# Two products in a row for each expert of a first layer, in place of folded weights

## The diff under test

The folds go, and with them the high and low parts of the folded weights and of the tile's turned rows. Each expert's `Wi`, which lies transposed in memory, is turned back by four transposes (`turn_w`, in the third batch). In a block a step `inner` multiplies a tile with two experts' `Wi` in float32, ScalarE copies the product, and `mix` multiplies that with the two experts' `Wo` in float32. ScalarE's copy per fold stays as one per turned expert; VectorE's subtractions for the low parts go. All eight `WiT` have a place of their own and are loaded in two parts, the `Wo` in two further parts. The fifth set's values move from the fourth batch's fillers to the third's; half of the eighth set's keys moves from the sixth to the seventh.

```diff
-               2: both("keys", 4) + [("fold", e) for e in range(E // 2)] + [("split_weights", 1, 1), ("pair_queries", 1)] + [("fold", e) for e in range(E // 2, E)],
-               3: both("values", 4) + both("keys", 5),
+               2: both("keys", 4) + [("pair_queries", 1)] + [("turn_w", e) for e in range(E)] + [("split_weights", 1, 1)] + both("values", 4),
+               3: both("keys", 5),
                4: both("values", 5) + both("keys", 6),
-               5: both("values", 6) + both("keys", 7),
-               6: both("values", 7) + [("load_w2",)]}
+               5: both("values", 6) + [("keys", 7, 0)],
+               6: [("keys", 7, 1)] + both("values", 7) + [("load_w2",)]}
...
+LOAD_WI_AT = 14.5
+LOAD_WO_AT = [17.5, 19.5]
...
-    steps = [[("project_out", 0, one), ("stats", 1, one)], [("norm", 1, one)], [("turn_x", 1, one)], [("parts_xT", t), ("route", 0, one)],
-             [("gates", 0, one)]]
-    steps += [[("mix", t, c)] for c in range(E // 2)]
+    steps = [[("project_out", 0, one), ("stats", 1, one)], [("norm", 1, one)], [("turn_x", 1, one)], [("route", 0, one), ("inner", t, 0)],
+             [("gates", 0, one), ("inner", t, 1)]]
+    steps += [[("mix", t, c)] + [("inner", t, c + 2)] * (c + 2 < E // 2) for c in range(E // 2)]
...
-                    for e in range(4):
-                        load_expert(e)
+                    load_wi(0)
+                elif kind == "load_wi":
+                    load_wi(step[1])
+                elif kind == "load_wo":
+
+                    if step[1] == 0:
+                        wait_relative_out(sp)
+                    for e in range(step[1] * E // 2, (step[1] + 1) * E // 2):
+                        sp.dma_start(wo[e][:, :, :], chunked(io["L0_Wo"][e])).then_inc(wo_loaded, 16)
...
-                            mm = pe.matmul(to[:, half * D:(half + 1) * D], wi[e % 4][:, c, half * P:(half + 1) * P],
-                                           wo[e % 4][:, c, :], start=(c == 0), stop=(c == KC - 1))
+                            mm = pe.transpose(to[:, half * D + c * P:half * D + (c + 1) * P], wiT[e][:, c, half * P:(half + 1) * P],
+                                              const[:, C_IDENT:C_IDENT + P])
...
+                elif kind == "inner":
...
+                    for i in range(2):
+                        for half in range(KC):
+                            at = (i * KC + half) * P
+                            for c in range(KC):
+                                mm = pe.matmul(to[:, at:at + P], wi[2 * ch + i][:, c, half * P:(half + 1) * P], xT[1][:, c, t * P:(t + 1) * P],
+                                               start=(c == 0), stop=(c == KC - 1))
...
-                    terms = [(xT_high, folded_high), (xT_high, folded_low), (xT_low, folded_high)]
-                    for c in range(KC):
-                        for i, (rows, w) in enumerate(terms):
-                            mm = pe.matmul(to[:, :], rows[:, c, t * P:(t + 1) * P], w[:, c, ch * L:(ch + 1) * L],
-                                           start=(c + i == 0), stop=(c == KC - 1 and i == len(terms) - 1))
+                    wait_drained(pe, ("inner", t, ch))
+                    wait_free(pe, step)
+                    for i in range(2):
+                        for c in range(KC):
+                            mm = pe.matmul(to[:, i * D:(i + 1) * D], inner[ch % 2][:, i, c, :], wo[2 * ch + i][:, c, :],
+                                           start=(c == 0), stop=(c == KC - 1))
...
+                    act.activation(inner[ch % 2][:, :, :, :].rearrange("p e c n -> p (e c n)"), psum(step)[:, :], ACT.Copy)\
+                       .then_inc(drains(step), 1)
...
-                    dve.tensor_tensor(folded_low[:, :, at], psum(step)[:, :].rearrange("p (c n) -> p c n", c=KC),
-                                      folded_high[:, :, at].bitcast(F32), ALU.subtract).then_inc(drains(step), 1)
...
-                    dve.tensor_tensor(xT_low[:, :, at], xT[1][:, :, at], xT_high[:, :, at].bitcast(F32), ALU.subtract).then_inc(xT_split, 1)
```

More of the change, by code:

```diff
@@ L112, in schedule @@
     beside[SPLIT_3_AT] += [("split_context", 3)]
+    beside[LOAD_WI_AT] += [("load_wi", 1)]
+    for part, at in enumerate(LOAD_WO_AT):
+        beside[at] += [("load_wo", part)]
     beside[FIRST_BLOCK[1]] += [("load_late",)]
@@ L233 @@
 GROUPS = {"relative_group": "relative", "scores_group": "scores"}
-FILLS = {"positions": "project", "keys": "project", "values": "project", "fold": "project", "queries": "turned",
+FILLS = {"positions": "project", "keys": "project", "values": "project", "turn_w": "project", "inner": "project", "queries": "turned",
          "project_out": "project", "project_a": "project", "turn_x": "project", "turn_a": "project", "qkv": "project",
@@ L326, in program @@
         at_fold = top[0]
-        wi = [place(f"wi{i}", [P, KC, D]) for i in range(4)]
-        wo = [place(f"wo{i}", [P, KC, D]) for i in range(4)]
+        wiT = [place(f"wiT{e}", [P, KC, D]) for e in range(E)]
         at_wk = top[0]
@@ L369, in program @@
         rk_pairs = place("rk_pairs", [P, KC, D], at=at_turned + 10240)
-        folded_high = place("folded_high", [P, KC, E * D], F32R, at=at_positions)
-        folded_low = place("folded_low", [P, KC, E * D], F32R, at=at_rel)
+        wi = [place(f"wi{e}", [P, KC, D], at=at_positions + 2048 * e) for e in range(E)]
+        wo = [place(f"wo{e}", [P, KC, D], at=at_rel + 2048 * e) for e in range(E)]
         mask_i = place("mask_i", [P, B, L], I32, at=at_fold)
         mask_f = place("mask_f", [P, B, L], at=at_fold)
-        xT_high = place("xT_high", [P, KC, T], F32R, at=at_fold + 8 * 1024)
-        xT_low = place("xT_low", [P, KC, T], F32R, at=at_fold + 10 * 1024)
+        inner = [place(f"inner{i}", [P, 2, KC, P], at=at_fold + (8 + 2 * i) * 1024) for i in range(2)]
         win = place("win", [P, KC, 3 * D], at=at_skew)
@@ L421, in program @@
         ctx_loaded, biases_loaded = sems("ctx_loaded", B), sem("biases_loaded")
-        wio_loaded = sems("wio_loaded", 4)
+        wiT_loaded, wo_loaded = sems("wiT_loaded", 2), sem("wo_loaded")
         mask_loaded, mask_ready = sem("mask_loaded"), sem("mask_ready")
@@ L439, in program @@
         ctx_high_ready, ctx_split = sem("ctx_high_ready"), sem("ctx_split")
-        xT_high_ready, xT_split, fold_high_ready = map(sem, ["xT_high_ready", "xT_split", "fold_high_ready"])
         dve_step, pool_step = sem("dve_step"), sem("pool_step")
@@ L539, in _, with load_wi @@
             write_negs(range(SETS))
-            def load_expert(e):
-                sp.dma_start(wi[e % 4][:, :, :], chunked(io["L0_WiT"][e])).then_inc(wio_loaded[e % 4], 16)
-                sp.dma_start(wo[e % 4][:, :, :], chunked(io["L0_Wo"][e])).then_inc(wio_loaded[e % 4], 16)
+            def load_wi(part):
+                for e in range(part * E // 2, (part + 1) * E // 2):
+                    sp.dma_start(wiT[e][:, :, :], chunked(io["L0_WiT"][e])).then_inc(wiT_loaded[part], 16)
             for step in STEPS:
@@ L566, in _ @@
                     sp.dma_start(wv[:, :, :], chunked(io["L1_WvT"])).then_inc(wv_loaded[1], 16)
[L567 to L572, removed]
+                elif kind == "turn_w":
+                    if step[1] == E - 1:
                         wait_filled(sp, step)
@@ L777, in _ @@
                                                start=(c + i == 0), stop=(c == KC - 1 and i == len(terms) - 1))
-                elif kind == "fold":
+                elif kind == "turn_w":
                     e = step[1]
-                    pe.wait_ge(wio_loaded[e % 4], 32 * (e // 4 + 1))
+                    pe.wait_ge(wiT_loaded[2 * e // E], 16 * E // 2)
                     wait_free(pe, step)
@@ L831, in _ @@
                                            start=(c == 0), stop=(c == KC - 1))
+                elif kind == "inner":
+                    t, ch = step[1:]
+                    if ch == 0:
+                        wait_drained(pe, ("turn_x", 1, (t,)))
+                        wait_drained(pe, ("turn_w", E - 2))
+                        wait_drained(pe, ("turn_w", E - 1))
+                    wait_free(pe, step)
[5 more added lines that the diff above has]
+                                               start=(c == 0), stop=(c == KC - 1))
                 elif kind == "mix":
@@ L834, in _ @@
                     if ch == 0:
-                        pe.wait_ge(xT_split, t + 1)
-                        wait_drained(pe, ("fold", E - 2))
-                        wait_drained(pe, ("fold", E - 1))
+                        pe.wait_ge(wo_loaded, 16 * E)
+                    wait_drained(pe, ("inner", t, ch))
                     wait_free(pe, step)
-                    terms = [(xT_high, folded_high), (xT_high, folded_low), (xT_low, folded_high)]
-                    for c in range(KC):
-                        for i, (rows, w) in enumerate(terms):
-                            mm = pe.matmul(to[:, :], rows[:, c, t * P:(t + 1) * P], w[:, c, ch * L:(ch + 1) * L],
```

(22 more changed lines are left out.)

## What the kernel has to compute

```python
x = x + tanh(g_xattn[0]) * L0_xattn(layernorm(x), ctx, ctx, ...)   # relative positions, causal
x = x + tanh(g_ffn[0])   * L0_ffn(layernorm(x), Wr, Wi, Wo)
x = x + tanh(g_xattn[1]) * L1_xattn(layernorm(x), ctx, ctx, mask, ...)
x = x + tanh(g_ffn[1])   * L1_ffn(layernorm(x), ...)

def L0_ffn(x, Wr, Wi, Wo):            # E = 8 experts, the 2 best per token, widths 256
    probs = softmax(xf @ Wr); topk_p, topk_i = top_k(probs, 2)
    hmix[t, k] = xf[t] @ Wi[topk_i[t, k]]        # no nonlinearity in between
    o[t, k]    = hmix[t, k] @ Wo[topk_i[t, k]]
    return sum(o * topk_p, over k)
```

## The kernel as it stood

| What | Value |
|---|---|
| time, median of 3 | 284.66 us (283.4 to 285.04) |
| the profiled execution | 286.52 us; span of its slowest core 284.7 us |
| spans of the 8 cores | 274.4 to 284.7 us |
| mean granted TensorE clock, by core | 0.952 to 0.981 |
| busy: TensorE, its weight loads, VectorE, ScalarE | 249.9, 204.2, 176.2, 157.7 us |
| chain that ended last, by engine | PE 49%, DVE 19%, ACT 9%, DMA 8%, issue 8% |
| folds on TensorE (L784), 64 instructions | 17.2 us |
| mixes on TensorE (L842), 48 instructions | 19.5 us |
| loads of `wi` and `wo`, 8 each, 256 KB each | 5.8 and 7.0 us from issue to landing |

### Its profile

How to read it: one execution, slowest core, us unless ns; L and a number is a source line. 1 busy time by engine, 2 the same in 40 slices (tenths; PEclk the granted TensorE clock), 3 DMA queues, 4 the chain that set the end, 5 groups by cost and what they waited for, 6 DMA issues and landing times.

```text
span 284.7 us, 6024 instructions; the slowest of 8 cores (274.4 to 284.7 us)
## 1 busy us (share of the span) xinstructions
PE 249.9 (88%) x2194; PEld 204.2 (72%) x2194; DVE 176.2 (62%) x475; ACT 157.7 (55%) x327; POOL 24.5 (9%) x39
## 2 busy tenths in 40 slices
PE   8779799999949968996987999988769899899896
PEld 7647578867738846874775887775458869799895
DVE  0382856887553655764557767885782657748853
ACT  1464656777524654448456355865477534339731
POOL 1470150300000000010001010011010110000000
PEclk9997979999977999998697999997999999999999
DMA  5997889989998953100007029409700000000000
GB/s 142 340 205 206 183 212 254 283 185 221 346 224 198 296 131 100 51 0 2 0 4 230 3 79 362 152 12 351 232 0 3 2 1 2 0 0 2 18 2 18
DMA packets 28684, 35.98 MB, mean 126 GB/s; under 512 B 2800, under 2 KB 20848, under 8 KB 28528
## 3 DMA queue, kind: packets, MB, share of 16 engines
q1 hardware_dynamic: 27920, 34.81, 44.4%
q10 hardware_dynamic: 736, 0.79, 1.1%
HBM read 27.01 MB, written 8.59 MB: 125 GB/s over the span
## 4 chain that ended last, share of the span: by engine, by line
PE 49%; DVE 19%; ACT 9%; DMA 8%; issue 8%; SPq 4%; POOL 2%; DVEq 0%; ACTq 0%
PE bank L874 6%; PE bank L763 6%; PE bank L891 6%; PE bank L784 5%; PE bank L714 5%; PE bank L776 4%; PE bank L842 4%; PE bank L791 4%; DVE probs L1248 4%; DMA wq<-in_L_WqT 3%; DMA scr_rel<-rel 3%; PE bank L806 3%; DMA skew<-scr_rel 2%; PE bank L850 2%; ACT probs L1036 2%
## 5 line engine op out<-in xcount | busy, mean ns | idle before, releaser
L1036 ACT ACTIVATE probs<-probs,small 128x512 f32<-128x512 f32 x64 | 45.8, 717 | 3.9 <-DVE small L1248 3.9
L791 PE MATMUL bank<-const,probs 128*128 128x128 f32 x256 | 39.4, 281 | 3.1 <-ACT probs L1036 1.5
L924 ACT ACTIVATE turned_p<-bank 128x352 f32<-128x352 f32 (+1 forms) x58 | 30.1, 519 | 21.1 <-PE bank L791 21.1
L791 PEld LDWEIGHTS bank<-const,probs 128*128 128x128 f32 x256 | 30.4, 144 | 10.4 <-issue 4.8
L874 PE MATMUL bank<-xT,w 128*128 128x128 f32 x256 | 30.9, 275 | 0.0
L874 PEld LDWEIGHTS bank<-xT,w 128*128 128x128 f32 x256 | 30.1, 192 | 0.2
L1248 DVE CUSTOM_DVE_ANT_0 probs<-bank,skew 128x512 f32<-128x512 f32 x32 | 20.6, 686 | 9.2 <-DMA skew<-scr_rel 6.0
L784 PE MATMUL bank<-wo,wi 128*128 128x256 f32 x64 | 17.2, 422 | 5.7 <-DVE keys L1197 4.0
L1248 DVE CUSTOM_DVE_ANT_0 probs<-bank,mask_f 128x512 f32<-128x512 f32 x32 | 20.7, 687 | 1.9 <-ACT probs L1036 1.2
L806 PE MATMUL bank<-turned_p,values 128*32 128x128 f32 (+2 forms) x512 | 16.6, 275 | 5.8 <-DVE expand L1100 4.3
L1062 ACT ACTIVATE hiddenT<-bank 128x512 f32<-128x512 f32 x16 | 9.5, 596 | 20.8 <-PE bank L874 20.7
(11 more groups left out here) (151 smaller groups left out, 510.3 us busy)
## 6 DMA issues: line engine op xcount, KB each, us to landing
w<-in_w SPq DMA_DIRECT2D x16, 512.0 KB, 7.4
scr_rel<-rel SPq DMA_DIRECT2D x16, 256.0 KB, 4.7
skew<-scr_rel SPq DMA_DIRECT2D x16, 256.0 KB, 5.3
ctx<-in_ctx_T SPq DMA_DIRECT2D x4, 512.0 KB, 10.6
scr_rel<-rel SPq DMA_DIRECT2D x16, 128.0 KB, 4.1
skew<-scr_rel SPq DMA_DIRECT2D x16, 128.0 KB, 4.2
wi<-in_L_WiT SPq DMA_DIRECT2D x8, 256.0 KB, 5.8
wo<-in_L_Wo SPq DMA_DIRECT2D x8, 256.0 KB, 7.0
```

Of the source, the lines that this page charges most:

```text
L791: mm = pe.transpose(to[:, at - first:at + size], probs[u % 6][:, k * P:(k + 1) * P], const[:, C_IDENT:C_IDENT + P])
L924: ins = eng.tensor_copy(to, src) if on_vector(u) else eng.activation(to, src, ACT.Copy)
L1036: act.activation(probs[u % 6][:, :], probs[u % 6][:, :], ACT.Exp, bias=bias, scale=-1.0, accum_out=acc).then_inc(exp_done, 1)
```

## Timing with the edit

Change in run time: +2.3%.

The changed kernel takes 1.0229 times as long as the kernel before, with a 95% interval of 1.017 to 1.0288: at 284.5 us before, 6.5 us more (4.8 to 8.2). The three times of the changed kernel that count are 289.0, 289.8 and 291.9 us. Executions in which a group of cores ran at a lower clock are left out here and in every experiment, and where the profile of an experiment had such cores, only its other cores are read.

A forecast was written before the change was run, and what follows sets the result against it. TensorE was taken to set the pace between 60 and 210 us wherever it has a filler or block; 13.5 us of gains against 15.4 us of losses gave about +2 us: 286.5 us, range 278.5 to 292.5 us.

The forecast's parts named there:

- TensorE's work: Whole kernel: some 27 us of folds and mixes removed, transposes and two products added, about 7.5 us more in all.
- The second products: Both blocks: eight second products of eight instructions, 1.92 us each as in an experts step, 15.4 us added.
- the turning: Third batch: eight times four transposes of 0.59 us, 4.7 us of TensorE added.
- what goes: TensorE time removed: eight folds of 1.99 us and eight mixes of 1.40 us, some 27 us.
- The second block: Second tile's block: 9.3 us longer by its products, less 1.4 us for the half of the keys that leaves it.
- That half of the keys: Moved out of the second block: costs about 1 us later, where VectorE mostly sets the pace.
- The third batch: Loses 11 us of folds, takes 2.8 us of values; gives back about 8 us on the path.
- the first block: First tile's block: 6.5 us longer, 9.3 us of products less the values moved out.
- the limit of the third batch: Third batch: ScalarE, with its copies kept, becomes the limit once the folds go; no separate size given.
- The skew load: Ahead of the third batch: 5.87 us load behind four weight loads, not eight, lands about 4 us earlier.
- the low clock after the gap before the first fold: Granted clock of 0.79 from 82 to 97 us after the idle gap; counted as 1.5 us gained.
- The rival way to a faster kernel: First products fill TensorE's waits, third batch's clock full: each block 3 us less, end near 280 us; over 0.5% faster: 0.37.

## Review

### Why the prediction came out on the right side with too small a loss

The main cause of the measured loss of 6.5 us (4.8 to 8.2) is TensorE time in the two tiles' blocks. A mix of two experts was six fast `float32r` products, 1.40 us; it is now a first product of about 1.8 us and a second of 1.73 us in float32. Eight times, this takes 28.7 us in place of 12.2. In the stretch of the second block (the 33rd to the 48th of the 64 attention units, numbered 32 to 47) TensorE was busy for 36.8 of 40.3 us before and for 44.2 of 48.3 us after: its idle time did not shrink, so the added time came on top. With half of the products of the second block left out, and every step, copy and wait kept, the kernel took 0.9965 times the kernel before and the stretch of that block shrank from 48.3 to 41.9 us; in the kernel before, mixes lengthened from 1.40 to 3.20 us there alone made it 1.0276 times as long. The folds that paid for this took 15.3 us, of which the turning of the weights, four transposes for each expert, keeps 4.0.

The Trainium skill, in "FP8 and Floating Point Precision", section "TensorE Precision Notes", says that true float32 takes four passes through the array. The trace agrees roughly: four float32 products of 256 columns took 1.73 us, 0.43 each, and twelve `float32r` products of 256 columns 1.43 us, 0.12 each, a factor of 3.6.

The forecast was 286.5 us, some 2 us more; the measured 6.5 us more lie near the upper end of its range of 278.5 to 292.5 us. Step by step:

- TensorE's work was forecast to grow by about 7.5 us in all; it grew by 5.2 us. The second products were taken at an experts step's 1.92 us, and most took 1.73; the turning was taken at 4.7 us and took 4.0; what goes was taken at 27 us and took 27.5.
- The second block was forecast to grow by 9.3 us of products less the 1.4 us of keys that leave it. The sum, +7.9 us, is what was measured (40.3 to 48.2 us for these units, median of the cores), but by luck: two errors cancel. The products brought 7.9 us and not 9.3, and the keys gave back nothing: with that half of the keys put back into the block alone, the stretch was just as long, 48.2 to 48.4 us.
- That half of the keys was forecast to cost about 1 us later: it cost 0.9 us at a full clock, from 13.7 to 14.6 us in the eight units from 48 on, where it now stands; with the keys put back it was 13.7 us again.
- The third batch was to give back 8 us and the first block to take 6.5, as a pair 1.5 us less. On cores that no transfer and no low clock in the third batch delays, the stretch that holds both (from unit 14 to unit 32) took 61.8 or 61.9 us before (one core of the kernel before, and four of it when one expert's weights were loaded in place of eight) and 60.7 or 60.8 us after, 1.1 us less. This too is partly luck: TensorE's own sum there is 2.7 us less (11.3 less, 8.6 more), and two cores of the changed kernel, one with loads left out and one with the keys put back, took 59.2 and 59.3 us with a full clock to the end of the stretch. On all cores of the changed kernel as it is, a low clock that the forecast did not have takes back about 1.5 us. ScalarE did not become the limit of the third batch: it was busy for 24.2 of 37.4 us there, TensorE for 33.8. The first block's added time is paid as well: with half of its products left out the stretch took 54.0 us and not 61.6.
- The skew load was to land 4 us earlier, and the low clock after the gap before the first fold to go, for 1.5 us: this is the step that was mis-sized. These 5.5 us were read from the slowest core, whose TensorE sat idle for 4.0 us ahead of the first fold; the other seven had 0 to 3.8 us there. From unit 14 to unit 32 the median core stood 3.9 us above the undelayed 61.8 us before and 0.9 us above 60.7 us after, so that the term was worth 3.0 us. That it exists was shown on the kernel before: with one expert's weights loaded in place of eight it took 280.3 and 281.3 us beside 284.3 and 285.2 us, and the wait ahead of the first fold was gone on all cores.
- The wait that the change brings, the first mix on the last `Wo`, was not in the prediction. It is up to 2.0 us, and none on three of the eight cores; with 2.75 MB of the loads left out the median of that stretch fell by 1.0 us.
- The rival way to a faster kernel, in which the first products fill TensorE's waits in the blocks, did not come: TensorE was idle for 3.5 us of the second block's stretch before and for 4.1 us after.

Between the medians of the cores, the units from 14 to 32, to 48 and to 56 changed by -4.1, +7.9 and +0.6 us, or 4.4 in all, and the cores end 4.7 us later, where +2 us was predicted. The measured 6.5 us is the ratio of slowest cores; its interval begins at 4.8 us. How much of the remaining 1.8 us is the chance of which core is delayed, these runs do not settle.

### What to carry to other kernels

Price a change of algebra by the stage it lands in: here 11.3 us of work left the third batch, which also waited for transfers and the clock, and 16.5 us entered the two blocks, where TensorE was the limit, so that nearly each microsecond there was paid. A weight folded once and kept in two fast parts can beat two float32 products even if it costs more to make: here 15.3 us of folds and 12.2 us of mixes stood against 4.0 us of turning and 28.7 us of products. Read a wait on all cores before it goes into a sum: the slowest core's 4.0 us was not the median's.

### What the runs showed of the hardware

Not expected: a stretch of low clock that the change brought onto every core. In the changed kernel TensorE waits 2.2 us for an exponential after unit 30, as the waits of core 7 between 107 and 132 us show (who waited for whom: us in total, times, longest us):

```profile
PE bank L796 <- ACT probs L1055: 2.2, 1, 2.2
```

About its end the granted clock falls to half (1.2 GHz) for part of the units up to 32, on all eight cores: a mean of 0.93, and 23.8 or 23.9 us from unit 24 to unit 32. In the kernel before two shorter waits of about 1.5 and 1.3 us stand there, and six of eight cores kept the full clock, 22.2 to 22.3 us. With most of these loads left out of the changed kernel, one core kept it and took 22.4 us. So the low clock cost about 1.5 us of what the folds gave back. The wait alone does not decide it: with half of the first block's products left out, the same wait of 2.2 us stands on all eight cores, and four of them keep the full clock. What does decide it is not shown.
